# Three conversions of a quantized feed-forward chain move from VectorE to ScalarE

## What was changed

The two casts to int32 and the copy to bf16 (L827, L867 and L871) are no longer VectorE operations but ScalarE activations with the identity function. The first comes right after the activation of L815, in `emit_t0`; the other two form a new function, `emit_act2(ft-1)`, which ScalarE's queue has after `t0(ft)`. ScalarE's order is now `gagb(ft-1)`, `t0(ft)`, `act2(ft-1)`, and TensorE waits for `yt` on ScalarE's semaphore.

```diff
@@ -790,7 +790,7 @@
                 if first_w2_wait:
                     wait("tensor", "dCW2", v_w2b)
                     first_w2_wait = False
-                hv, t0v, rfv, gbv = {}, {}, {}, {}
+                hv, t0v, rfv, gbv, t3v = {}, {}, {}, {}, {}
 
                 def emit_h(ft):
                     slot = ft % 3
@@ -808,7 +808,8 @@
                 def emit_t0(ft):
                     slot = ft % 3
                     off = 512 * slot
-                    Fv = HS[ft % 2]["f"]
+                    S_ = HS[ft % 2]
+                    Fv = S_["f"]
                     wait("scalar", "cPE", hv[ft])
                     wait_drain("scalar", ("chain", ft % 2))
                     vt0 = inc("scalar", "cAC", 1,
@@ -816,16 +817,16 @@
                                   out=Fv[0][:], in_=pf[:, off:off + 512], func=AF.Identity,
                                   bias=b1adj[:, ft:ft + 1], scale=256.0))
                     add_drain(("h", slot), "cAC", vt0)
-                    t0v[ft] = vt0
+                    wait("scalar", "cAC", vt0)
+                    t0v[ft] = inc("scalar", "cAC", 1,
+                                  lambda sc, S_=S_: sc.activation(out=S_["i"][1][:], in_=S_["f"][0][:],
+                                                                  func=AF.Identity))
 
                 def emit_stage1(ft):
                     S_ = HS[ft % 2]
                     Fv, Iv = S_["f"], S_["i"]
                     wait("vector", "cAC", t0v[ft])
                     wait_drain("vector", ("chain", ft % 2))
-                    dvv1 = inc("vector", "cDV", 1,
-                               lambda v_, Iv=Iv, Fv=Fv: v_.tensor_copy(out=Iv[1][:], in_=Fv[0][:]))
-                    wait("vector", "cDV", dvv1)
                     inc("vector", "cDV", 1,
                         lambda v_, Iv=Iv: v_.tensor_scalar(out=Iv[2][:], in0=Iv[1][:], scalar1=mA[:],
                                                            scalar2=None, op0=ALU.bitwise_and))
@@ -862,19 +863,25 @@
                     dve3 = inc("vector", "cDV", 1,
                                lambda v_, Fv=Fv: v_.scalar_tensor_tensor(out=Fv[0][:], in0=Fv[4][:], scalar=256.0,
                                                                          in1=Fv[2][:], op0=ALU.mult, op1=ALU.add))
-                    wait("vector", "cDV", dve3)
-                    dvy1 = inc("vector", "cDV", 1,
-                               lambda v_, Iv=Iv, Fv=Fv: v_.tensor_copy(out=Iv[1][:], in_=Fv[0][:]))
-                    wait("vector", "cDV", dvy1)
-                    wait_drain("vector", ("ytr", ft))
-                    dvq = inc("vector", "cDV", 1,
-                              lambda v_, ft=ft, Iv=Iv: v_.tensor_scalar(out=yt[:, ft, :], in0=Iv[1][:],
-                                                                        scalar1=1.0, scalar2=None, op0=ALU.mult))
-                    fill[("yt", ft)] = dvq
-                    drain[("chain", ft % 2)] = [("cDV", dvq)]
+                    t3v[ft] = dve3
+
+                def emit_act2(ft):
+                    S_ = HS[ft % 2]
+                    Fv, Iv = S_["f"], S_["i"]
+                    wait("scalar", "cDV", t3v[ft])
+                    vy1 = inc("scalar", "cAC", 1,
+                              lambda sc, Iv=Iv, Fv=Fv: sc.activation(out=Iv[1][:], in_=Fv[0][:],
+                                                                     func=AF.Identity))
+                    wait("scalar", "cAC", vy1)
+                    wait_drain("scalar", ("ytr", ft))
+                    q = inc("scalar", "cAC", 1,
+                            lambda sc, ft=ft, Iv=Iv: sc.activation(out=yt[:, ft, :], in_=Iv[1][:],
+                                                                   func=AF.Identity))
+                    fill[("yt", ft)] = q
+                    drain[("chain", ft % 2)] = [("cAC", q)]
 
                 def w2_sl0_partial(ftw):
-                    wait("tensor", "cDV", fill[("yt", ftw)])
+                    wait("tensor", "cAC", fill[("yt", ftw)])
                     for tt in range(4):
                         off2 = 512 * (3 + tt)
                         if ftw == 0:
@@ -894,6 +901,8 @@
                         emit_t0(ft)
                     if ft >= 1:
                         emit_tail(ft - 1)
+                    if ft >= 1:
+                        emit_act2(ft - 1)
                     if ft < NF:
                         emit_stage1(ft)
                     if ft >= 5:
@@ -908,7 +917,7 @@
                     if sl == 1:
                         v_by_tt = [0, 0, 0, 0]
                         for ft in range(NF):
-                            wait("tensor", "cDV", fill[("yt", ft)])
+                            wait("tensor", "cAC", fill[("yt", ft)])
                             for tt in range(4):
                                 off = 512 * (3 + tt)
                                 if ft == 0:
```

## The program it belongs to

```python
h = jnp.einsum('bsd,df->bsf', x, w1) + b1        # x: layernorm output, dim 1024, ff 4096
h = float2fix(h, 8)                               # round(h * 256) / 256
xq = float2fix(h, 8)
y = jnp.interp(xq, _PWL_X, _PWL_Y)                # linspace(-4, 4, 33), exact GELU
y = jnp.where(xq > 4.0, xq, jnp.where(xq < -4.0, 0.0, y))
h = float2fix(y, 8)
out = jnp.einsum('bsf,fd->bsd', h, w2) + b2
x = x + float2fix(out, 8)
```

## Baseline

| | before |
|---|---|
| median of the runs | 4015.27 us (4008.88 to 4021.66) |
| profiled execution, its own time | 4000.11 us |
| its span, slowest core | 3998.4 us |
| TensorE busy | 2277.7 us (57%) |
| VectorE busy | 1674.2 us (42%) |
| ScalarE busy | 652.1 us (16%) |
| L803, first-layer matmuls: busy, idle before | 747.8 us, 769.1 us, released by ScalarE L815 |
| L857, first operation of the tail: idle before | 185.9 and 183.9 us for the two buffer sets, released by ScalarE L849 |

### Its profile

The page is one execution under the profiler, slowest core; times in us unless marked ns, Lnnn a source line. Parts: engine busy times, 40 slices in busy tenths (PEclk is TensorE's granted clock), DMA queues, the critical chain, the costliest instruction groups (busy, mean ns, idle before and its releaser), DMA issues.

```text
span 3998.4 us, 27625 instructions; the slowest of 8 cores (3983.5 to 3998.4 us)
## 1 busy us (share of the span) xinstructions
PE 2277.7 (57%) x8086; PEld 854.6 (21%) x8086; DVE 1674.2 (42%) x3204; ACT 652.1 (16%) x1097; POOL 116.4 (3%) x168
## 2 busy tenths in 40 slices
PE   2012967675776676056556565565564665665564
PEld 2000323221333232012212121221221221222121
DVE  0054321023222004046366366366365464563663
ACT  0021000122000113022122022022121121121220
POOL 0000000111000112100000000000000000000000
PEclk9955988787888888567777777776776876777776
DMA  9946010026110004920100200100101001001001
GB/s 109 123 132 142 1 21 1 0 87 177 32 22 0 1 21 165 164 40 1 58 16 0 74 0 16 58 0 19 55 0 41 33 1 48 27 0 55 24 0 58
DMA packets 195071, 182.29 MB, mean 46 GB/s; under 512 B 156390, under 2 KB 156518, under 8 KB 193386
## 3 DMA queue, kind: packets, MB, share of 16 engines
q1 hardware_dynamic: 170540, 105.03, 10.5%
q0 software_dynamic: 5952, 33.56, 6.4%
q10 hardware_dynamic: 18432, 41.95, 2.8%
HBM read 134.36 MB, written 58.72 MB: 48 GB/s over the span
## 4 chain that ended last, share of the span: by engine, by line
PE 35%; DVE 26%; issue 10%; ACT 10%; DMA 7%; another core or an unknown queue 6%; SPq 3%; POOL 2%; DVEq 1%; ACTq 1%; POOLq 0%
PE pf L803 8%; PE pf L485 6%; PE pf L918 6%; DMA ys<-fX 4%; PE pf L628 4%; PE pf L520 3%; PE pf L569 3%; ACT hs0f L849 2%; ACT hs1f L849 2%; SPq L262 2%; DVE hs1i L830 1%; DVE hs0i L830 1%; DVE hs1f L837 1%; DVE hs1i L827 1%
## 5 line engine op out<-in xcount | busy, mean ns | idle before, releaser
L803 PE MATMUL pf<-z2cm,w1b 128*128 128x512 bf16 x2048 | 747.8, 533 | 769.1 <-ACT hs0f L815 392.4
L803 PEld LDWEIGHTS pf<-z2cm,w1b 128*128 128x128 bf16 x2048 | 234.8, 122 | 1241.0 <-issue 1168.4
L884 PE MATMUL pf<-w2b,yt 128*128 128x512 bf16 x1024 | 361.6, 491 | 156.3 <-DVE yt L871 156.3
L918 PE MATMUL pf<-w2b,yt 128*128 128x512 bf16 x1024 | 246.1, 401 | 114.0 <-DVE fY1I L943 114.0
L485 PE MATMUL pf<-W1q,xcm 128*128 128x512 bf16 x1024 | 237.0, 385 | 44.2 <-DVE xcm L466 44.2
L943 DVE CAST fY1I<-pf 128x512 int32<-128x512 f32 x64 | 44.2, 691 | 433.6 <-PE pf L927 253.2
L884 PEld LDWEIGHTS pf<-w2b,yt 128*128 128x128 bf16 x1024 | 125.8, 125 | 388.7 <-issue 348.8
L815 ACT ACTIVATE hs0f<-pf,st_b1adj 128x512 f32<-128x512 f32 x128 | 85.5, 668 | 603.4 <-DVE fX L948 494.7
L846 ACT ACTIVATE hs1f<-hs1i 128x512 f32<-128x512 int32 x128 | 80.6, 629 | 630.4 <-DVE hs1f L837 630.4
L667 PE MATMUL pf<-pwT,acm 128*128 128x512 bf16 x512 | 144.0, 432 | 65.2 <-DVE x1t L693 62.5
L846 ACT ACTIVATE hs0f<-hs0i 128x512 f32<-128x512 int32 x128 | 80.5, 629 | 603.7 <-DVE hs0f L837 603.7
(11 more groups left out here) (124 smaller groups left out, 2489.6 us busy)
## 6 DMA issues: line engine op xcount, KB each, us to landing
xst<-xs SPq DMA_DIRECT2D x64, 512.0 KB, 3.6
x1b<-x1scr SPq DMA_DIRECT2D x64, 512.0 KB, 3.9
x1scr<-x1t ACTq DMA_DIRECT2D x32, 512.0 KB, 3.5
ys<-fX ACTq DMA_DIRECT2D x64, 256.0 KB, 3.5
x16scr<-xs POOLq DMA_DIRECT2D x2, 4096.0 KB, 61.9
z2scr<-z2t ACTq DMA_DIRECT2D x32, 256.0 KB, 2.1
w1b<-w POOLq DMA_DIRECT2D x8, 1024.0 KB, 31.4
w2b<-w POOLq DMA_DIRECT2D x8, 1024.0 KB, 75.6
```

Of the source, the lines that this page charges most:

```text
L803: t.matmul(pf[:, off:off + 512], w1b[:, j, 128 * ft:128 * (ft + 1)], z2cm[:, j, :], start=(j == 0), stop=(j == ND - 1)))
L884: t.matmul(pf[:, off2:off2 + 512], yt[:, ftw, 128 * tt:128 * (tt + 1)], w2b[:, ftw, 0:512], start=(ftw == 0), stop=False))
L918: t.matmul(pf[:, off:off + 512], yt[:, ft, 128 * tt:128 * (tt + 1)], w2b[:, ft, 512:1024], start=(ft == 0), stop=False))
```

## Measured

The kernel now needs 10.0% less time.

The changed kernel is faster: the ratio of its time to the time before is 0.9005, 95% interval 0.8973 to 0.9038. Applied to the 4015.27 us of before, that is 3616 us (3603 to 3629). The plain medians, 3690.72 us of 11 runs after and 4027.70 us of 10 runs before, lie higher because in a part of the runs some cores showed a lower granted clock; the ratio leaves such runs out. Its profiled execution took 3593.37 us.

What follows compares the result with a forecast made beforehand. The VectorE-ScalarE chain, not TensorE, was taken to bound each iteration: 6.71 - 1.47 - 0.15 = 5.09 us, taken as 5.15. 256 x 1.56 = 399 us saved, about 5 given back: about 3620 us, range 3570 to 3700.

Steps and rivals of the forecast that it cites:

- the VectorE - ScalarE round trip bounds the loop: Feed-forward loop: VectorE and ScalarE hand one chain to and fro, 6.71 us per iteration; TensorE is not the limit.
- the three operations take their start-to-start distances out of the loop: VectorE's part of each iteration: moving two casts and a copy takes out 1.47 us, from L867's start to L830's.
- the second term: First mask (L830), which does not need the tail's output (L863): starts about 0.15 us before the dependent cast L867 did.
- ScalarE's new passes tie with VectorE's path: Between tail and next Gelu: two added ScalarE passes make its path 5.00 us, a tie with VectorE's 5.09 us.
- TensorE at its low clock: Twelve matmuls per iteration need at most 5.36 us at low clock; may cost a little, so 5.15 us taken.
- 256 times the saving: All 8 x 32 iterations of the loop: each saves 1.56 us, so 399 us go.
- 5 us given back at the chunk ends: Chunk ends: ScalarE's two passes come before the last second-layer matmuls and give back about 5 us.
- The other side: ScalarE passes or self-waits of some 1.5 us: path 6.6 us or more, about 4000 us; within 2% 0.03, slower 0.01.

## Afterwards

### Why the prediction was right

The prediction was a fall to about 3620 us, between 3570 and 3700; measured were 3616 us (ratio 0.9005). The main cause of the 10%: VectorE's share of a closed loop became shorter. In each of the 256 iterations of the feed-forward loop (8 chunks of tokens, 32 slices of features each), VectorE and ScalarE hand one chain to and fro. Before, the round trip took 6.71 us, of which VectorE filled 5.27 with nine operations and stood idle for 1.44 while ScalarE computed two Gelus. With the casts and the copy on ScalarE, VectorE fills 3.61 us with six operations and the round trip takes 5.05 us; the eight loops took 1253.2 us in place of 1648.1, and that is 394.9 of the 406.6 us by which the span fell.

- **That the VectorE - ScalarE round trip bounds the loop, and TensorE does not**: right. With a third of TensorE's matmuls left out of each iteration the period stayed at 5.05 us. With only the last cast and the copy moved, TensorE's mean granted clock was higher (0.815) than with all of the change (0.802), and the kernel slower. The rise from 0.769 before to 0.802 is thus a companion of the gain, not its source: with a third of the matmuls out the clock fell to 0.775, and the period stayed at 5.05 us.
- **That the three operations take their start-to-start distances out of the loop, 1.47 us, plus 0.15 us because the mask need not wait for the tail**: right, and slightly low. Computed 5.09 us, measured 5.05. The mask starts 0.61 us after the last tail operation, where the dependent cast started 0.79 us after it, so the second term was 0.18 us. With the opening cast alone moved, the period fell by 0.53 us (time ratio 0.9655); with the last cast and the copy alone moved, by 1.13 us (ratio 0.9277); the sum is the whole 1.66 us. Which engine writes the result for the second layer matters by 0.07 us an iteration only: that is what one wait costs that goes with the write, and it is part of the 1.13 us.
- **That ScalarE's new passes tie with VectorE's path**: right. Predicted 5.00 us for ScalarE's path against 5.09 for VectorE's; measured 5.05 for VectorE's and, by an estimate from the run with one mask less, 5.04 for ScalarE's. With ScalarE's two last passes left out, and the result written unrounded by VectorE, the period stayed at 5.05 us in the first chunk; with one VectorE mask of 0.40 us left out it fell by only 0.03 us (0.09 in the first chunk); with both left out it fell to 4.65 us in the first chunk and 4.72 in the others. The tie hardly costs anything yet, but it ends the gain: a further operation taken from VectorE alone is worth 0.03 us an iteration here.
- **That TensorE at its low clock, 5.36 us for twelve matmuls, may cost a little, so 5.15 us and not 5.09**: these 0.06 us did not show. With a third of TensorE's work gone the period was the same 5.05 us. Whether twelve matmuls an iteration at the low level throughout would set the pace stays open: over the eight loops of the changed kernel the mean granted clock was 0.825.
- **256 times the saving, and 5 us given back at the chunk ends**: the count was too high, and it came out by partial luck. 256 x 1.66 would be 425 us. The first distance in a chunk did not shrink (4.05 us before, 4.24 after, in seven of the chunks), which is about 8 x 1.85 = 15 us less; in the first chunk the saving was 1.59 us, which is 2 us less. At the chunk ends one iteration drains, 8 x 1.66 = 13 us of the sum; 10.2 came, so the ends gave back 3 us where 5 had been put down, and such a difference is within what the cores differ by. The part ahead of the loops gave 1.6 us. So 425 - 15 - 2 - 3 + 2 comes, within rounding, to the 406.6 us of the spans. The predicted saving per iteration was 0.10 us too small (26 us over 256 iterations) and the count too large by 17 us; the two errors were in opposite directions, and so 399 - 5 = 394 us came near.
- **The other side, ScalarE passes or its waits on itself of some 1.5 us with an int32 or bf16 output, and no gain**: did not occur. A ScalarE cast to int32 takes 0.631 us, a copy to bf16 0.630, and a pass that waits for the one before it starts 0.09 us after its end.

### What to carry to other kernels

Where two engines hand one chain to and fro, find the round trip in the timeline and add up start-to-start distances along it; the busy shares (42% and 16% here) say nothing of it. An operation may move to the slower engine at a worse price (0.63 us for 0.43) and still pay, as long as it runs in that engine's idle part of the round trip; the gain ends where the two paths to the next hand-over are equally long, and from there only a cut on both sides counts. Move the parts one at a time: savings that add up, as here, support the account of the loop. And count the iterations that really have the period: of 256 here, the first of each chunk did not shrink.

### What the runs showed of the hardware

- A wait on the engine's own last result costs about 0.18 us on VectorE. An operation with such a wait starts 0.10 us after the end of the one before it, one that waits for nothing new 0.08 us before that end. Operations of 0.69 us with a wait between them start 0.79 to 0.80 us apart, and the next without one 0.61 us after; two masks of 0.48 us start 0.40 us apart, and the scaling that waits for the second 0.59 us after it. The Trainium skill, page "VectorE: DVE Perf Modes", section "The DRAIN you can't avoid", reports that semaphores between chained copies cost nothing extra. These traces, of other operations, don't agree, and the measurement decides; that page of the Trainium skill also says that an operation that isn't held starts earlier, and that agrees with the 0.08 us.
- A second wait in front of an operation, on a semaphore that was passed long ago, costs 0.07 us on VectorE and 0.06 us on ScalarE. On VectorE it shows as 0.17 us idle in place of 0.10, and the profile then names a TensorE matmul as releaser that had nothing to do with it. Periods in chunks with and without that wait were 6.71 and 6.64, 6.18 and 6.11, 4.72 and 4.65 us where it is in VectorE's queue; with one mask left out, where it is in ScalarE's queue and ScalarE sets the pace, 5.02 and 4.96 us.
- On ScalarE, with passes of 0.63 us, a pass that waits for the one before it starts 0.72 us after it (L873 to L878 in the first chunk); with the second wait in front, in the other chunks, 0.78 us. An independent one starts 0.53 to 0.54 us after (L847 to L850).
